# A decoder layer on one core: two shared-expert groups ahead of the routed tiles and six behind them, with the weight split and the register loads moved forward

### What does this kernel compute?

```python
def _ffn(xn, rw, W1, W2):
    ms = jnp.mean(xn * xn, axis=-1, keepdims=True)
    h = xn * jax.lax.rsqrt(ms + RMS_EPS) * rw
    return jax.nn.silu(h @ W1) @ W2
gates = jax.nn.softmax(xf @ router_w, axis=-1)
top_v, top_i = jax.lax.top_k(gates, TOP_K)          # 2 of 14
masked = jnp.zeros_like(gates).at[jnp.arange(N)[:, None], top_i].set(top_v)
masked = masked / (masked.sum(axis=-1, keepdims=True) + EPS)
routed = jax.vmap(lambda rw_, W1_, W2_: _ffn(xf, rw_, W1_, W2_))(rms_w, w1, w2)
routed_out = jnp.einsum('end,ne->nd', routed, masked)
shared = jax.vmap(lambda rw_, W1_, W2_: _ffn(xf, rw_, W1_, W2_))(rms_w_s, w1_s, w2_s).sum(0)   # 2 experts
x = x + routed_out + shared
```

### What does the change do?

`EARLY`, the number of shared groups ahead of the tiles, goes from 4 to 2; groups 2 and 3 run behind the tiles with groups 4 to 7, and VectorE adds them after the first half's combines. `shared` is cut into `shared_hidden` and `shared_out`: TensorE does the first product of group 0 ahead of `rank(0)` and that of group 1 ahead of the second half's transposes. The tokens' transposes and logits of the first half stand earlier in TensorE's and ScalarE's lists. The high part of the weights (ScalarE) and the low part (VectorE) are written before the second half's logits. The list of experts by tile (`tile_experts`) is cut off from `plan`, and the register loads wait for the plan alone. The banks of counts and ranks change with it.

```diff
-EARLY = HALF_GROUPS
+EARLY = 2
-        begin, end = sb("begin", [P, ROUTED]), sb("end", [P, ROUTED])
+        begin, end = sb("begin", [P, ROUTED]), sb("end", [P, 2, ROUTED])
-        COUNT_BANKS, ROW_BANKS = (1, 6), (3, 7)
+        COUNT_BANK, ROW_BANKS = 6, (5, 7)
@@ scalar
-            copy_turned(0)
-            copy_turned(1)
+            for g in range(HALF_GROUPS):
+                copy_turned(g)
 
             copy_spec(GROUPS - 1)
             copy_ctx(GROUPS - 2)
             copy_values(GROUPS - 2)
-            copy_turned(2)
-            copy_turned(3)
...
             copy_mix(GROUPS - 1)
+            shared_silu(0)
             copy_values(GROUPS - 1)
+            w1_flat = w1_sb.rearrange("p n f -> p (n f)")[:, 0:W1_COLS]
+            act.wait_ge(w1_ready, 4)
+            nc.scalar.activation(w1_hi, w1_flat, ACT.Copy).then_inc(w1_split, 1)
             deviations(1)
-            shared_silu(0)
+            shared_silu(1)
             scale_odd(1)
...
-            for g in range(1, EARLY):
-                shared_silu(g)
-            w1_flat = w1_sb.rearrange("p n f -> p (n f)")[:, 0:W1_COLS]
-            act.wait_ge(w1_ready, 4)
-            nc.scalar.activation(w1_hi, w1_flat, ACT.Copy).then_inc(w1_split, 1)
@@ vector
+            def tile_experts(h):
...
             scale_even(1)
-            shift_logits(1)
-            add_shared(0, 4)
-            choose(1)
-            plan(1)
-            add_shared(1, 5)
-            for g in range(2, EARLY):
-                add_shared(g, 4 + g % 2)
             dve.wait_ge(w1_split, 1)
             nc.vector.tensor_tensor(w1_lo, w1_sb.rearrange("p n f -> p (n f)")[:, 0:W1_COLS], w1_hi.bitcast(F32), ALU.subtract)\
                 .then_inc(w1_split, 1)
+            tile_experts(0)
+            add_shared(0, 4)
+            shift_logits(1)
+            choose(1)
+            plan(1)
+            tile_experts(1)
+            add_shared(1, 5)
...
+            dve.wait_ge(combined, TOP_K * HALF)
+            for g in range(EARLY, HALF_GROUPS):
+                add_shared(g, 4 + g % 2)
             for c in range(CHUNKS):
                 if c >= EARLY - HALF_GROUPS:
                     add_shared(HALF_GROUPS + c, 4 + c % 2)
@@ tensor
+            def load_experts():
+
+                pe.wait_ge(plan_ready, 1)
+                for n in range(0, TILES, TILES // 3):
+                    pe.reg_load(pairs[n:n + TILES // 3], w_offset[0:1, n:n + TILES // 3])
...
             cross(GROUPS - 3)
+            turn_tokens(2)
+            turn_tokens(3)
+            project_logits(0)
+            project_logits(1)
             turn_spec(GROUPS - 1)
             project_ctx(GROUPS - 2)
-            project_logits(0)
-            project_logits(1)
-            turn_tokens(2)
-            turn_tokens(3)
+            project_logits(2)
+            project_logits(3)
             project_values(GROUPS - 2)
             correlate(GROUPS - 1)
-            project_logits(2)
-            project_logits(3)
             turn_mix(GROUPS - 2)
...
             turn_mix(GROUPS - 1)
+            pe.wait_ge(w1_ready, 4)
+            pe.wait_ge(xrT_ready, HALF_GROUPS)
+            pe.wait_ge(logits_shifted, 1)
+            shared_hidden(0)
             rank(0)
             project_values(GROUPS - 1)
             cross(GROUPS - 1)
 
-            pe.wait_ge(w1_ready, 4)
-            pe.wait_ge(dest_ready, 1)
-            shared(0, 4)
+            shared_out(0, 4)
+            shared_hidden(1)
             for g in range(HALF_GROUPS, GROUPS):
                 turn_tokens(g)
...
-            shared(1, 5)
+            shared_out(1, 5)
             rank(1)
-            for g in range(2, EARLY):
-                pe.wait_ge(shared_added, g - 1)
-                shared(g, 4 + g % 2)
+            load_experts()
...
-            pe.wait_ge(plan_ready, 1)
             pe.wait_ge(w1_split, 2)
             pe.wait_ge(shared_added, EARLY)
-            for n in range(0, TILES, TILES // 3):
-                pe.reg_load(pairs[n:n + TILES // 3], w_offset[0:1, n:n + TILES // 3])
             for n in range(ALL_TILES + LAG):
                 tile_slot(Tile(n % TURN, n // TURN))
```

More of the change, by code:

```diff
@@ L1134, in plan @@
                 dve.wait_ge(ranked, 2 * (h + 1))
-                then(nc.vector.tensor_scalar(count_n[:], bank(COUNT_BANKS[h])[:, 0:ROUTED], float(P - 1), None, ALU.add))
+                then(nc.vector.tensor_scalar(count_n[:], bank(COUNT_BANK)[:, 0:ROUTED], float(P - 1), None, ALU.add))
                 then(nc.vector.tensor_scalar(count_m[:], count_n[:], 0xFFFF - (P - 1), None, ALU.bitwise_and))
@@ L1139, in plan @@
                 then(nc.vector.tensor_reduce(begin[:], spread_e, AX_X, ALU.add))
+                nc.vector.tensor_tensor(end[:, h], begin[:], count_m[:], ALU.add)
                 then(nc.vector.tensor_tensor(
@@ L1147, in plan @@
                 nc.vector.tensor_copy(dest[:, :, b], dest_f[:, :, b]).then_inc(dest_ready, 1)
-                then(nc.vector.tensor_tensor(end[:], begin[:], count_m[:], ALU.add))
+            def tile_experts(h):
                 behind = past[0:1, 0:TILES * ROUTED].rearrange("p (j e) -> p j e", e=ROUTED)
                 tiles = tile_e[:, h * TILES:(h + 1) * TILES]
-                then(nc.vector.tensor_tensor(behind, end[0:1].unsqueeze(1).broadcast_to([1, TILES, ROUTED]),
+                then(nc.vector.tensor_tensor(behind, end[0:1, h].unsqueeze(1).broadcast_to([1, TILES, ROUTED]),
                                              tile_start[0:1].unsqueeze(2).broadcast_to([1, TILES, ROUTED]), ALU.is_le))
@@ L1553, in turn_tokens @@
                 if g == HALF_GROUPS:
-                    pe.wait_ge(tops, GROUPS * (2 * G))
-                    pe.wait_ge(ctx_o_ready, GROUPS)
+                    pe.wait_ge(dest_ready, 1)
                 pe.wait_ge(xr_odd_ready if g % 2 else xr_even_ready, (g // 2 + 1) * G)
@@ L1585, in rank @@
                 if h == 0:
-                    pe.wait_ge(hats_ready, GROUPS)
+                    pe.wait_ge(tops, GROUPS * (2 * G))
+                    pe.wait_ge(ctx_o_ready, GROUPS)
                 else:
@@ L1598, in rank, with shared_hidden @@
                 for b in range(HALF):
-                    last = nc.tensor.matmul(bank(COUNT_BANKS[h])[:, 0:ROUTED], ones_h[:], half[:, b * ROUTED:(b + 1) * ROUTED],
+                    last = nc.tensor.matmul(bank(COUNT_BANK)[:, 0:ROUTED], ones_h[:], half[:, b * ROUTED:(b + 1) * ROUTED],
                                             start=(b == 0), stop=(b == HALF - 1))
                 last.then_inc(ranked, 1)
-            def shared(g, b):
+            def shared_hidden(g):
                 for m in range(SHARED):
@@ L1608, in shared, with shared_out @@
                         nc.tensor.matmul(bank(2 * m + c), w1_sb[:, ROUTED + m, c * P:(c + 1) * P],
-                                         xrT[:, bass.ds(g * GT, GT)], start=True, stop=True).then_inc(hidden_made, 1)
+                                         xrT[:, g * GT:(g + 1) * GT], start=True, stop=True).then_inc(hidden_made, 1)
+            def shared_out(g, b):
                 for m in range(SHARED):
@@ L1619, in shared @@
                 last.then_inc(shared_made, 1)
+            def shared(g, b):
+                shared_hidden(g)
+                shared_out(g, b)
+            pairs = [pe.alloc_register(f"w_offsets_{n}") for n in range(TILES)]
+            offsets = {}
+            def load_experts():
+                pe.wait_ge(plan_ready, 1)
+                for n in range(0, TILES, TILES // 3):
+                    pe.reg_load(pairs[n:n + TILES // 3], w_offset[0:1, n:n + TILES // 3])
             turn_spec(0)
@@ L1672, in _ @@
             pe.wait_ge(xrT_ready, GROUPS)
-            shared(1, 5)
+            shared_out(1, 5)
             rank(1)
-            for g in range(2, EARLY):
-                pe.wait_ge(shared_added, g - 1)
-                shared(g, 4 + g % 2)
+            load_experts()
             w2_flat = w2_sb.rearrange("p n c e -> p (n c e)")
-            pairs = [pe.alloc_register(f"w_offsets_{n}") for n in range(TILES)]
-            offsets = {}
             def unpack(n):
```

### What does the profiler show before the change?

One profiled execution on the slowest core, in us unless ns is written; L12 is line 12 of the kernel. 1 busy time (PEld: TensorE's weight loads), 2 busy tenths in 40 slices (PEclk: granted clock), 3 DMA queues, 4 the chain that ended last, 5 costly groups with the idle time before them and its releaser, 6 DMA issues.

```text
span 763.7 us, 25590 instructions
## 1 busy us (share of the span) xinstructions
PE 651.8 (85%) x9669; PEld 557.8 (73%) x9669; DVE 534.6 (70%) x1622; ACT 452.5 (59%) x1666; POOL 436.1 (57%) x401
## 2 busy tenths in 40 slices
PE   2668899999999999999986888975795799999970
PEld 1356788888888888888865776765573699999750
DVE  5958788888888888887874148886563466678322
ACT  3247887787887877877877546662542244444320
POOL 2644866686676776776752225540577750266474
PEclk9978999999999999999999899997798799999995
DMA  9870000000000000000000330000112243455432
GB/s 268 246 233 3 4 3 4 3 3 3 3 3 3 3 3 3 3 3 3 3 3 3 110 111 2 1 1 1 37 50 76 85 145 108 121 156 143 118 79 62
DMA packets 58613, 42.27 MB, mean 55 GB/s; under 512 B 5882, under 2 KB 53762, under 8 KB 58500
## 3 DMA queue, kind: packets, MB, share of 16 engines
q1 hardware_dynamic: 53952, 31.17, 14.3%
q0 software_dynamic: 4096, 8.40, 3.7%
q10 hardware_dynamic: 452, 1.13, 0.4%
HBM read 22.59 MB, written 18.09 MB: 53 GB/s over the span
## 4 chain that ended last, share of the span: by engine, by line
PE 65%; DVE 12%; issue 8%; POOL 7%; ACT 5%; DMA 2%; POOLq 0%; SPq 0%; DVEq 0%; ACTq 0%
PE banks L1339 8%; PE banks L1382 5%; PE banks L1722 5%; PE banks L1354 4%; PE banks L1294 4%; POOL arena_c L505 4%; PE banks L1397 4%; PE banks L1296 3%; PE banks L1295 3%; PE banks L1362 3%; PE banks L1705 3%; PE banks L1717 3%; PE banks L1405 2%; PE banks L1321 2%; PE banks L1322 2%
## 5 line engine op out<-in xcount | busy, mean ns | idle before, releaser
L561 ACT ACTIVATE arena_b<-banks,negmax 128x128 f32<-128x128 f32 (+1 forms) x512 | 168.6, 368 | 5.2 <-DVE negmax L918 5.1
L408 POOL TENSOR_TENSOR arena_a<-arena_a 128x1024 f32<-128x1024 f32 x64 | 153.0, 2391 | 32.6 <-DVE arena_a L902 32.6
L414 POOL TENSOR_TENSOR arena_b<-arena_b,rsums 128x384 f32<-128x384 f32 x128 | 103.5, 830 | 101.4 <-DVE rsums L928 101.4
L902 DVE TENSOR_TENSOR arena_a<-banks,tabs 128x1024 f32<-128x1024 f32 x128 | 150.4, 1214 | 5.8 <-PE banks L1296 5.5
L561 ACT ACTIVATION_READ_ACCUMULATOR arena_b<-banks,negmax 128x1 f32 x512 | 120.6, 236 | 0.0
L571 ACT ACTIVATE arena_b<-banks 128x384 f32<-128x384 f32 x128 | 56.9, 499 | 77.9 <-PE banks L1382 77.6
L505 POOL DMA_INDIRECT arena_c<-y_rows,dest x64 | 61.3, 958 | 71.0 <-DMA y_rows<-arena_a 46.6
L488 POOL DMA_INDIRECT x_rows<-arena_c,dest x64 | 65.0, 1016 | 32.1 <-issue 19.2
L772 ACT ACTIVATE arena_a<-banks 128x256 f32<-128x256 f32 x90 | 34.5, 384 | 78.5 <-PE banks L1722 60.5
L1339 PE MATMUL banks<-wo_sb,arena_c 128*128 128x128 f32 x512 | 67.8, 289 | 5.8 <-ACT arena_c L579 2.4
L1339 PEld LDWEIGHTS banks<-wo_sb,arena_c 128*128 128x128 f32 x512 | 63.1, 202 | 10.5 <-issue 7.9
(11 more groups left out here) (202 smaller groups left out, 1602.0 us busy)
## 6 DMA issues: line engine op xcount, KB each, us to landing
x_rows<-zeros SPq DMA_DIRECT2D x2, 2880.0 KB, 17.9
arena_a<-x_rows SPq DMA_DIRECT2D x30, 192.0 KB, 2.5
y_rows<-arena_a SPq DMA_DIRECT2D x30, 192.0 KB
xs<-in_x SPq DMA_DIRECT2D x4, 512.0 KB, 11.6
arena_b<-in_w SPq DMA_DIRECT2D x1, 2048.0 KB, 9.9
out_x<-xs SPq DMA_DIRECT2D x8, 256.0 KB, 2.4
x_rows<-arena_c,dest POOLq DMA_INDIRECT x64, 2.2
arena_c<-y_rows,dest POOLq DMA_INDIRECT x64, 2.5
```

The source lines that it names most:

```text
L408: nc.gpsimd.tensor_tensor(qkT[:, s % 2, a], parts[:, m % 2, 0], parts[:, m % 2, 1], ALU.add).then_inc(rope_done, 1)
L414: nc.gpsimd.tensor_tensor(blocks, blocks, rsums[:, t % 2, a].unsqueeze(2).broadcast_to([P, BLOCKS, HT]), ALU.mult)\
L561: last = nc.scalar.activation(probs[:, t % 2, a, stretch(n)], bank(S_BANK + a)[:, stretch(n)], ACT.Exp, bias=negmax[:, a, n:n + 1], accum_ ...
L902: nc.vector.tensor_tensor(parts[:, m % 2].rearrange("p u h (n t) -> p (u h) n t", t=2 * T)[:, two], raw.unsqueeze(1).broadcast_to([P, 2, G ...
```

### How long did it take before?

| | before |
|---|---|
| median of 3 | 764.15 us (762.0 to 766.1) |
| profiled execution, its own time | 765.56 us |
| its span in the trace | 763.7 us |
| PE busy, share of the span | 651.8 us, 85% |
| DVE / ACT / POOL busy | 534.6 / 452.5 / 436.1 us |
| load of three tiles (arena_a<-x_rows, 192 KB), issue to landing | 2.5 us |
| scatters (L488), 64 | 65.0 us busy, 1016 ns each |
| gathers (L505), 64 | 61.3 us busy, 958 ns each |
| one shared group, L1608 x8 and L1616 x32: the first ahead of the tiles / the last behind them | 4.42 and 5.44 us / 3.60 and 3.74 us |
| first matmul of the tiles / last | 596.67 / about 712 us |

### What did the forecast say?

The prediction took the first tile's start to be bound by register loads before and by the scattered rows after: 596.67 - 583.9 = 12.8 us gained, other terms cancelling or free; 764.15 - 12.8, rounded to 752 us, range 748 to 756.

### Faster or slower?

Run time went down by 1.7%.

The changed kernel takes 751.52 us (749.77 to 751.87) against 763.96 us for the kernel before: 12.44 us less, ratio 0.9829, 95% interval 0.9804 to 0.9855. The profiled execution took 751.57 us, its span is 749.7 us.

What follows compares the result with a forecast made beforehand.

Steps and rivals of the forecast that it cites:

- What sets the tiles' start: Ahead of the first expert tile: rows, there at 583.9, replace register loads ending at 596.67 as last condition; 12.8 us gained.
- One reading on the way: Ahead of the tiles: VectorE, busy with shared groups, writes the low part of the weights only until 586.89.
- Two terms that were let cancel: Before the rows' load: earlier first-half plan and scatters, some 2 us gained; scatter beside the weight split, 2.3 us lost.
- the prediction's rows at 583.9: First tile's rows: load issued at 581.36 after the first half's scatters, there 2.5 us later, setting the tiles' start.
- The second term: First half's scatters: one beside the weight split takes 3.52 us where another took 1.18, so 2.3 us lost.
- the first term: Ahead of the scatters: earlier transposes and logits may bring the first half's plan and scatters some 2 us forward.
- as a block: From the first tile on: the tiles and all behind them move together with the tiles' start, 12.8 us earlier.
- The six groups: Tail: one every 7.08 us, ending at 755.0, last sum 0.7 us later, before the last combine at 757.25; no cost.
- The counterpart: Tail: at 9.9 us a group, six groups end 15 us behind the old last combine's start, about 766 us; slower 0.03.

Runs made afterwards that it cites:

- the memset tried here: The changed kernel with VectorE's subtraction for the low part of the weights replaced by a same-size memset to zero at the same place: 752.20 us.

### Why was the prediction right?

**What sets the tiles' start.** The prediction read that before the change the rows were not the last thing the first tile waits for: the weight split ended at 586.89, 9.78 us of register loads followed it, and the rows had been there since about 583.9. This holds. In the changed kernel TensorE's wait of 18.16 us ahead of the first tile is ended by the load of the rows, and the register loads no longer show. That is the main cause of the result: the tiles start 11.9 us earlier, counted in both traces from a ScalarE copy in code that the change leaves alone (441.67 us before, 439.45 after), and the median fell by 12.44 us (763.96 to 751.52). A gain of 12.8 us, to 752 us, had been predicted. One reading on the way was off. The prediction had VectorE write the split late because it was busy with shared groups. The row ahead of the split, the sum of the fourth group, shows that VectorE had been waiting for TensorE's work on that group (timeline of the kernel before):

```profile
582.39 0.69 DVE L1164 TENSOR_TENSOR xs<-xs,banks 128x512 f32<-128x512 f32 x1 [6.32 <-PE banks L1616]
```

Moving the groups away takes that wait out, so the forecast doesn't change.

**What takes the register loads off the path.** The prediction took the early split, the early register loads and the two groups as one thing. The runs part them, and the parts do not add. With the two groups moved and nothing else, the kernel took 756.56 us against 764.21: 7.65 us gained. With all the rest of the change and the two groups back in front, 756.07 us: 8.1 us gained. The sum would be 15.8 us, the whole change gives about 12.4. Each part alone leaves the register loads last (2.77 us and 5.76 us behind the rows); together they let the loads end ahead of the rows, and the surplus is slack. The place of the split and of the register loads, which stands in the change's name, adds little to the rest of the change: with both put back and everything else kept, the tiles start 1.3 us later and the median is 752.21 us, not to be told from 751.52. The loads had nearly enough room already. In that run the offsets that they read were written 130.5 us behind the untouched copy (569.05 - 438.51), and 134.9 us behind it (574.57 - 439.69) when the groups alone were moved. Of these 4.3 us, 3.6 are there already at the first scatter's start (95.4 against 98.9), and a part of that is difference between executions, as the kernel before had 97.4 with the same code up to there as the run with 98.9. What the other reorderings give (the logits, the transposes, the cut of the shared groups, the list of experts by tile) was not tried one by one.

**Two terms that were let cancel.** The prediction set some 2 us for an earlier plan of the first half against 2.3 us for one scatter held up beside the weight split. It gave no row that shows the 2 us, and it took the 2.3 from the first scatter's 1.18 us, where the others take 0.97. Measured in the two traces, the first scatter starts 2.0 us earlier, counted from the untouched copy, and the scatter beside the subtraction took 3.67 us where its neighbours took 0.97, 2.7 us lost. So the prediction's rows at 583.9 were a little early: on the time scale of the kernel before, the tiles start at 582.54 + 2.2 = 584.8. The second term was tested: with the subtraction moved behind the first half's scatters the load of the rows was issued 2.5 us earlier and the tiles started 1.4 us earlier, since the subtraction then was the last. That kernel took 749.41 us, but its interval overlaps that of the changed kernel. The size of the first term is not fixed by these runs. Where the code up to the first scatter is as in the kernel before, its start lies at 97.4 and 98.9 us behind the copy; where it is as in the changed kernel, at 95.3 to 96.6. That the two terms came out nearly equal was in part luck.

**The tiles, and six groups behind them.** The prediction moved the tiles and all behind them as a block. From the first tile to the first shared group behind the tiles it is 115.8 us before (712.49 - 596.67) and 116.2 in the changed kernel (698.78 - 582.54). The six groups were to end under 2 us ahead of the last combine, at no cost. The last sum ends and VectorE waits another 1.48 us for the gathers. From the first group behind the tiles to the end it is 50.9 us with six groups, 51.2 us in the kernel before with four, and 51.2 us with the two groups moved alone. The counterpart, a tail at 9.9 us a group, did not come: the six groups came 7.0 to 7.1 us apart, as the four had.

### What carries over to other kernels?

Work ahead of a stage with several conditions has to be judged against the one that comes last: list for each when it is met. Bringing the last one forward is worth only its overhang over the next, and bringing another forward is worth nothing. Two ways of removing the same overhang don't add up. Work that is freely movable belongs beside a long chain of another engine (here the gathers behind the tiles, 40 us from the first to the last), and it fits as long as its own chain ends ahead of that one; and a VectorE instruction like the subtraction and the memset tried here (3.0 to 3.9 us long) is better placed where no chain of GpSimd's DMAs is waited for.

### What did the runs show of the hardware?

A scatter that GpSimd issues while VectorE runs the 3.9 us subtraction ends only behind it. In the kernel before, the changed one, and the runs with the groups alone moved, the groups put back, the split put back and the subtraction behind the scatters, the scatter's row ends 0.84 to 0.85 us after the subtraction's, whether it was the 6th of the first half, one of its last four or one of the second half: for example 541.38 + 3.67 = 545.05 against 540.33 + 3.88 = 544.21. Only one scatter is hit each time, since the next ones wait in line behind it. A scatter that had begun just before the subtraction (540.10 us in the changed kernel) took its usual 0.97 us, and the subtraction took 3.87 to 3.89 us in all six. The Trainium skill, "SBUF — State Buffer", section "SBUF: two separate sides", tells of a lock that bears on this: VectorE and GpSimd share a port pair, and one of them holds it for a whole instruction, VectorE when it runs in a two-port mode or when it has two inputs in SBUF, the latter only against a GpSimd instruction that reads SBUF. The subtraction has two inputs in SBUF, and the scatters that begin beside it agree with such a lock; the rows don't show which part of a scatter needs the ports. I had not expected the memset to do the same, with 4.28 us. It has no input in SBUF, so the second condition does not explain it, and that run doesn't show in which mode it ran.

The register loads are not small: in the kernel before they took 9.78 us of "issue" for 45 registers, 217 ns each, and with the split and the register loads put back, 9.42 us from the subtraction's end to the first tile (573.44 to 582.86). The Trainium skill, "Runtime: NRT & Kernel Launch", section "Instruction fetch mechanics", gives about 200 ns for each register that a TENSOR_LOAD of the runtime's preamble fills, even in bulk. The figure here, for loads from SBUF within the kernel, is close to that. The register loads count as no engine's busy time and show only as "issue" in the chain.
